# The loads of x's rows move from SyncE's DMA queue to GpSimd's in a conditioned mixture kernel

**Trace summary.** How to read it: one execution, slowest core, us unless ns; L and a number is a source line. 1 busy time by engine, 2 the same in 40 slices (tenths; PEclk the granted TensorE clock), 3 DMA queues, 4 the chain that set the end, 5 groups by cost and what they waited for, 6 DMA issues and landing times.

```text
span 1380.2 us, 25102 instructions
## 1 busy us (share of the span) xinstructions
PE 1360.9 (99%) x10056; PEld 1097.9 (80%) x10056; DVE 874.5 (63%) x1434; ACT 433.0 (31%) x641; POOL 63.1 (5%) x126
## 2 busy tenths in 40 slices
PE   6999999999999999999999999999999999999999
PEld 5787787877877878778778888888888888888887
DVE  5882754626726637456178867776677766777764
ACT  4544324333343243233334422222122221222220
POOL 1200102002002010020000000000000000000000
PEclk9999999999999999999999999999999999999999
DMA  7315434243352254432457866666666656666651
GB/s 252 123 62 167 149 112 135 69 154 116 122 161 92 77 166 134 145 115 71 161 171 245 301 235 221 231 218 212 223 214 235 228 211 211 221 232 226 221 198 62
DMA packets 164467, 238.11 MB, mean 173 GB/s; under 512 B 11646, under 2 KB 128254, under 8 KB 162814
## 3 DMA queue, kind: packets, MB, share of 16 engines
q1 hardware_dynamic: 159902, 233.41, 49.4%
q0 software_dynamic: 3840, 1.97, 0.6%
q10 hardware_dynamic: 608, 1.11, 0.2%
HBM read 156.76 MB, written 77.59 MB: 170 GB/s over the span
## 4 chain that ended last, share of the span: by engine, by line
PE 94%; DMA 3%; DVE 1%; SPq 1%; issue 0%; ACT 0%; DVEq 0%
PE chain_a L1202 25%; PE bank_a L1177 23%; PE bank_bc L1177 19%; PE chain_c L1202 13%; PE chain_b L1202 6%; PE bank_bc L1137 4%; PE bank_bc L1123 4%; DMA x_in<-in_x 2%; DVE w_f L800 0%; DMA w_f<-in_L_ffn_A 0%; DVE out_u L856 0%; DVE w_f L757 0%; DVE w L821 0%; SPq L293 0%; DVE b_turned L790 0%
## 5 line engine op out<-in xcount | busy, mean ns | idle before, releaser
L1202 PE MATMUL chain_a<-w,op 128*128 128x512 f32 x1536 | 363.9, 389 | 0.0
L1177 PE MATMUL bank_a<-slot,w 128*128 128x512 f32 x1536 | 360.8, 392 | 0.9 <-issue 0.5
L1202 PEld LDWEIGHTS chain_a<-w,op 128*128 128x128 f32 x1536 | 288.3, 188 | 59.9
L1177 PEld LDWEIGHTS bank_a<-slot,w 128*128 128x128 f32 x1536 | 285.7, 188 | 62.7 <-issue 2.3
L1177 PE MATMUL bank_bc<-slot,w 128*128 128x512 f32 x1152 | 266.1, 390 | 0.0
L1177 PEld LDWEIGHTS bank_bc<-slot,w 128*128 128x128 f32 x1152 | 215.6, 188 | 51.0 <-issue 6.5
L1202 PE MATMUL chain_c<-w,op 128*128 128x512 f32 x768 | 184.5, 389 | 0.0
L1202 PEld LDWEIGHTS chain_c<-w,op 128*128 128x128 f32 x768 | 144.1, 188 | 29.9
L952 DVE TENSOR_TENSOR io<-chain_a,io 128x512 f32<-128x512 f32 x128 | 88.3, 690 | 120.9 <-PE chain_a L1202 120.9
L764 DVE TENSOR_TENSOR slot<-b,slot 128x1024 fp32r<-128x1024 f32 x32 | 39.2, 1225 | 174.6 <-ACT slot L599 174.6
L667 ACT ACTIVATE op<-p 128x512 fp32r<-128x512 f32 x96 | 57.3, 629 | 294.2 <-DVE p L914 231.6
(11 more groups left out here) (59 smaller groups left out, 860.4 us busy)
## 6 DMA issues: line engine op xcount, KB each, us to landing
x_in<-in_x SPq DMA_DIRECT2D x64, 512.0 KB, 4.5
p<-h_dram SPq DMA_DIRECT2D x32, 1024.0 KB, 7.9
gt<-g_dram SPq DMA_DIRECT2D x256, 128.0 KB
io<-in_x SPq DMA_DIRECT2D x32, 1024.0 KB, 5.4
out<-io SPq DMA_DIRECT2D x31, 1024.0 KB, 3.9
h_dram<-out_t SPq DMA_DIRECT2D x96, 256.0 KB, 2.3
h_dram<-out_u SPq DMA_DIRECT2D x8, 1024.0 KB, 5.4
b_stage<-in_L_ffn_B SPq DMA_DIRECT2D x8, 512.0 KB, 4.1
```

The source lines that it names most:

```text
L1177: last = nc.tensor.matmul(up_bank(j, m), w7[j][:, a, c, m * P:(m + 1) * P], o[:, b, c % 2, :], start=(first and c == 0 and i == 0), stop=( ...
L1202: last = nc.tensor.matmul(chain_of(q, j), o[:, a, kt, :], w[:, b, kt, :], start=(first and kt == 0 and i == 0), stop=(kt == HK - 1 and i = ...
```

**Timings so far.**

| what | before |
|---|---|
| median of three runs | 1381.3 us (1381.17 to 1381.53) |
| the profiled execution's own time | 1381.88 us |
| its span in the trace | 1380.2 us |
| TensorE matmul busy | 1360.9 us (99%) |
| VectorE, ScalarE, GpSimd busy | 874.5, 433.0, 63.1 us |
| granted TensorE clock | 1.0 |
| x_in loads | 64 of 512 KB, median 4.5 us from issue to landing |
| DMA engines, mean rate | 173 GB/s |

**Reference program.**

```python
# x: (128, 64, 1024), 128 items; condition: 128 ints in 0..15; weights: (16, 64, 64)
y = einsum('bct,bcd->bdt', x, weights[condition])          # each item's own 64x64 matrix
xf = y.reshape(8192, 1024)
scores = xf @ Wr.T                                          # 64 experts
gates = softmax(top_k(scores, 16)), spread into G, zero elsewhere   # (8192, 64)
h = einsum('nd,krd->nkr', xf, A)                            # 64 experts of rank 16
out = einsum('nkr,kdr->nd', h * G[:, :, None], B) * 2.0
return x + out
```

**Modification.** All blocks of x from the second pair on are issued by GpSimd, each pair's eight behind that pair's matrices, and count on semaphores of their own; the first pair's stay with SyncE. The waits ahead of each load are the same as before.

```diff
+        xp_landed = [sem(f"xp_landed{i}") for i in range(2)]
...
+        def load_x(eng, r, k):
+            n = STEPS8 * r + k
+            if n >= 2:
+                eng.wait_ge(y_ps, n - 1)
+            if k < 2 and r - 1 in B_COMBINED:
+                for i in range(4):
+                    eng.wait_ge(bw_stored[i], 16 * (B_COMBINED[r - 1] + 1))
+            gi, pair = BATCH[r][k]
+            g = 2 * r + gi
+            landed = x_landed[k % 2] if r == 0 else xp_landed[k % 2]
+            eng.dma_start(x_in[:, k % 2, :, :],
+                          x_rows[g * G:(g + 1) * G, pair * 2 * P:(pair + 1) * 2 * P]
+                          .rearrange("(t p) d -> p t d", p=P)).then_inc(landed, 16)
...
         @block.sync
...
             for q in range(UPAIRS):
...
                 if combine:
                     load_b_tiles(q)
-                else:
-                    load_x(q + 1, 0)
-                    load_x(q + 1, 1)
...
                 if combine:
                     store_combinations(q)
-                    if more:
-                        load_x(q + 1, 0)
-                        load_x(q + 1, 1)
...
                 store_u(q)
                 if more:
-                    load_x(q + 1, 2)
-                    load_x(q + 1, 3)
                     store_gates(q)
...
                 for m in range(2):
                     store_h(q, 6, m)
-                if more:
-                    load_x(q + 1, 4)
-                    load_x(q + 1, 5)
-                else:
+                if not more:
                     load_residual(0)
                 for m in range(2, HK):
                     store_h(q, 6, m)
-                if more:
-                    load_x(q + 1, 6)
-                    load_x(q + 1, 7)
...
         @block.gpsimd
...
             for r in range(1, UPAIRS):
                 if r > 1:
                     pool.wait_ge(cond_next[r % 2], 16 * (r // 2))
                 for gi in range(2):
                     load_cond_weights(pool, r, gi, range(TILES))
+                for k in range(STEPS8):
+                    load_x(pool, r, k)
...
-                pe.wait_ge(x_landed[k % 2], 16 * (4 * r + k // 2 + 1))
+                if r == 0:
+                    pe.wait_ge(x_landed[k % 2], 16 * (k // 2 + 1))
+                else:
+                    pe.wait_ge(xp_landed[k % 2], 16 * (4 * (r - 1) + k // 2 + 1))
```

More of the change, by code:

```diff
@@ L302, in _ @@
         def _(sp):
[L303 to L314, removed]
             def load_cond(r):
@@ L465, in _ @@
                 sp.dma_start(wr_stage[h * K:(h + 1) * K, :], w_router).then_inc(wr_landed, 16)
-            load_x(0, 0)
+            load_x(sp, 0, 0)
             sp.wait_ge(cond_in, 16)
             load_cond_weights(sp, 0, 0, range(TILES // 2))
-            load_x(0, 1)
+            load_x(sp, 0, 1)
             for m in range(2, MC):
                 load_a(sp, m)
-            load_x(0, 2)
+            load_x(sp, 0, 2)
             load_b(0)
-            load_x(0, 3)
-            load_x(0, 4)
-            load_x(0, 5)
+            load_x(sp, 0, 3)
+            load_x(sp, 0, 4)
+            load_x(sp, 0, 5)
             store_b(0)
-            load_x(0, 6)
-            load_x(0, 7)
+            load_x(sp, 0, 6)
+            load_x(sp, 0, 7)
             for q in range(UPAIRS):
```

**Predicted.** The prediction took TensorE, busy 99% of the span, to bound the kernel. Most of the four waits (3.0 us) would go, 1381.3 - 2 = about 1379.3; it predicted 1379.5 us, 8 in 10 between 1378.0 and 1392.

**Effect.** Run time went up by 1.6%.

| what | after |
|---|---|
| median of five runs | 1404.16 us (1400.27 to 1405.91) |
| ratio to the kernel before | 1.0162 (95% interval 1.0150 to 1.0173): slower, by less than 2% |
| the profiled execution's own time, and its span | 1400.27 us, 1398.6 us |
| TensorE matmul busy | 1364.1 us |
| granted TensorE clock, mean | 0.999 (0.995 to 0.999 over the five runs) |

The kernel became about 23 us slower (1404.2 against 1381.3).

A forecast was written before the change was run, and what follows sets the result against it.

The forecast's parts named there:

- at most about 3.0 us could be won: TensorE's waits for x in four later pairs make 3.0 us, 0.21% of the time, the ceiling of the gain.
- The four waits in the later pairs: TensorE's waits for x, one in each of four later pairs, 3.0 us together; at step 2 one is 0.94 us.
- the 1 MB store ahead of the load in SyncE's queue: Store of `out_u` at 291.63 us, step 2's load at 291.99; the load lands 7.5 us later, median 4.5.
- GpSimd's queue would cost no more than GpSimd's own work: Loads of x on GpSimd: its own work counts against the gain; up to some 2 us the 6.8 us slack covers.
- the median 4.5 us: Step 2's load from GpSimd's queue: issued at 291.8, plus 1 and 4.5, it lands at 297.3 us.
- GpSimd's work for a load would be about 1 us: GpSimd's cost for a 512-row block of x: about 1 us, hardly above the 520 ns for 64 rows.
- The way to slower that the prediction named: GpSimd's load cost grows with rows, 8 x 0.52 = 4.2 us: about 1402 us; slower in all has chance 0.33.

The follow-up runs named there:

- the kernel with 3072 bytes: The changed kernel with `dynamic_dma_scratch_size` 3072 in place of 1024, the gates' buffer sharing memory with the turned scores: 1393.06 us, 1.0094 of the kernel before.

**Why the prediction was wrong.**

The main cause of the slowdown is that GpSimd's queue had room for only one load of x, so that each load started only when the one before had landed. TensorE's wait for x grew from 4.1 to 20.0 us, and 13.4 us of that is the wait for step 3's block, which none of the seven later pairs had before. With the memory set aside for the queue (`dynamic_dma_scratch_size`) raised from 1024 to 1216 bytes and nothing else changed, the kernel took 1389.4 us, 1.0070 of the kernel before (1.0051 to 1.0088) in place of 1.0162; the idle time of GpSimd ahead of these loads that the profile puts down to no releaser fell from 183.7 to 6.6 us, and no step 3 waited. The second cause is SyncE's 1 MB store of `out_u`, which is under way beside the load of step 2; with room for several loads and the store held back too, the kernel took 1379.0 us (0.9979).

- **That at most about 3.0 us could be won** held within the intervals. The four waits in the later pairs sum to 2.9 us. The two fastest kernels, one with the loads on GpSimd's queue, room for several and the store held back, the other with the loads on SyncE's queue and the store issued behind those of steps 2 and 3, both came to 0.9979 of the kernel before, 2.9 us less (0.0021 of 1381; the intervals allow 1.5 to 4.3).
- **That the 1 MB store ahead of the load in SyncE's queue made those waits** was right, though the prediction only read it off the rows. With the loads left on SyncE and the store issued behind those of steps 2 and 3, none of the four waits was left, the wait for x fell from 4.1 to 0.5 us (all of it in the first pair) and the time to 1377.9 us.
- **That GpSimd's queue would cost no more than GpSimd's own work, with two loads under way at once as before,** is the step that failed and cost most. The sum has no term for one load that waits for another, and gives no reason for leaving it out. On SyncE's queue step 3's load was issued 1.0 to 2.4 us behind step 2's in the seven later pairs. On GpSimd's, step 3's load began 8.2 us after step 2's (211.53 against 203.37, where step 2's had landed at 211.2), and TensorE waited 13.4 us for step 3 in seven pairs.
- **That from GpSimd's queue step 2's load would land after the median 4.5 us, and most of the waits would go,** failed too. Leaving the queue took the load from behind the store, but put it beside it on the same DMA engines (the page of the kernel after counts SyncE's queue for 41.7% and GpSimd's for 7.3% of the same 16 engines' span): over the seven later pairs it landed 6.4 to 7.9 us after its issue, against 6.3 to 7.6 us behind the store in the kernel before. GpSimd also started it 0.4 us after its buffer was free, SyncE 0.1 us after, and TensorE's wait for step 2 rose from 2.9 to 5.1 us. The prediction said that the two share the engines, and then used the median landing of all loads of x. With the store held back, this load landed in 3.7 to 4.9 us.
- **That GpSimd's work for a load would be about 1 us** was right: 0.76 us for 512 rows against 0.52 for 64, so eight times the rows cost half as much again. The way to slower that the prediction named, 4.2 us in proportion to rows, gave 1402 us, close to the measured 1404.2, but by luck: its mechanism did not happen.

With room for several loads but the store where it was, the kernel took 1393.1 us (1.0094): the loads of steps 2 and 3 and the store then run together, and in the later pairs step 2 alone waits, about 12 us in seven pairs. With the store held back until step 3 is done, but no room, it took 1400.7 us (1.0132), since the wait moved on to step 5 (17.2 us in seven pairs). Only both together gave 1379.0 us (0.9979). So the two causes don't add up: what one cure is worth depends on the other. A smaller part of the loss is the clock: in the kernel after, TensorE waited 2.75 us up to 118.38 us, and of the stretch from 118 us the row below reads a mean granted clock of 0.72 (the third number from the end; from 118 to 121 us it is 0.50), where the kernel before has 1.00 from 50 to 702 us:

```profile
118.00:124.00 6.00, 5.62 (x78) 4.86 (x79) 0.00 (x0) 1.18 (x3) 1.51 (x2) 0.72 0.28 90
```

The 64 matmuls at 118.38 us took 1.99 us, against 1.16 for those at 112.75 us, at a clock of 1.00. TensorE's busy time is 3.2 us longer than before. The timed executions of the kernel after lie up to 5.6 us above the profiled one, at mean clocks of 0.995 to 0.999. The clock is not all of this spread, as the execution of 1404.16 us has the same 0.999 as the profiled one of 1400.27; what else makes it was not shown, as only the profiled one left a trace. Nor was it settled why the kernel with 3072 bytes came out 3.7 us above the one with 1216; the intervals overlap.

**What to carry to other kernels.**

Before loads move to another queue, ask how many of them that queue can have under way at once; for GpSimd's queue in this kernel that depended on the memory set aside for it (one load of x with 1024 bytes, two with 1216), and idle time of GpSimd with no releaser ahead of its loads (183.7 us) was how the lack of it looked in the profile. The second queue did not put the load ahead of the store, it put it beside it, where it landed no sooner (6.4 to 7.9 us against 6.3 to 7.6); where a small urgent load meets a large store that can wait, order within one queue can be the cheaper cure: here the store moved behind two loads on SyncE's queue gave the 0.2% that the change was after.

**What the runs showed of the hardware that was not expected.**

With `dynamic_dma_scratch_size` at 1024 bytes GpSimd's queue held back each load of x until 0.3 us or more after the landing of the one before, and the profile showed this as no wait that the program asked for: GpSimd stood idle for 1.7 to 7.4 us ahead of 45 of the 56 loads. With 1216 bytes the loads of steps 2 and 3 start 1.0 us apart: the step lies between 1024 and 1216 bytes for two loads of 512 rows of 1 KB. GpSimd makes such a load in 0.76 us, and two back to back in 1.50.

In the kernel with the store held back but no room, waits of TensorE of 3.5 us (up to 321.8 us and up to 420.9 us) went with stretches of 6 us at a mean granted clock of 0.64 to 0.79 (0.50 from 321 to 327 us and from 420 to 426 us). The same kernel's wait of 2.27 us was followed by a lower clock too (0.57 from 518 to 522 us), while waits of 2.27 and 2.42 us in the kernel after and of 2.55 us with 1216 bytes were not (1.00 in the stretches around them), so the length of the wait alone does not decide it in these traces.
